# Weights by order of need, a filled block ahead, and the second tile's relative products behind the second job

### What is the reference?

```python
x = x + 0.5 * ffn(layernorm(x))
x = x + attn(layernorm(x))
x = x + 0.5 * ffn(layernorm(x))

def ffn(x):                      # 8 experts of 352, a shared one of 192, top 2
    scores = softmax(x @ gate_w.T); comb = the two highest scores, else 0
    y = sum(comb[:, e:e+1] * ((silu(x @ w1[e]) * (x @ w3[e])) @ w2[e]) for e in range(8))
    return y + (silu(x @ sw1) * (x @ sw3)) @ sw2

def attn(x):                     # b, n, d = 4, 512, 128
    q, k, v = split(x @ qkv_w.T + qkv_b)
    logits = q @ k.T / sqrt(8)
    pos[i, j] = q[i] . rel_emb[h, j - i + 99]   # -1e8 where |j - i| > 99
    return softmax(logits + pos) @ v @ proj_w.T + proj_b
```

### Which lines change?

It does five things. (1) The first weights come in smaller parts, and the two up matrices of a part stand side by side and come in one transfer instead of two; all loads are issued by SyncE in another order, the identity and the small constants among them, and the own rows later. (2) A block of th is filled with ones, and TensorE multiplies it 12 times at the start and twice after the first norm. (3) The splits of the weights are put at fixed rounds behind the activation of the round; GpSimd makes both low parts of the first two parts; the gates are made after unit 1 instead of unit 0. (4) Pieces 8 to 15 move out of job 1 to the boundary behind it, in place of warming transposes, three ahead of the transposes back and five behind them, into three banks of their own, and all eight are copied by ScalarE. (5) The load of the Exp table moves behind the q and k projections. The cut diff:

```diff
@@ -73,12 +73,12 @@
 UNIT_AT = [sum(ROWS[:u]) for u in range(NU + 1)]
 WUP = UNIT_AT[-1]
 
-PARTS = [(0, 1), (1, 4), (4, 7), (7, 10), (10, 13), (13, 16), (16, 20), (20, NU)]
+PARTS = [(0, 1), (1, 2), (2, 4), (4, 7), (7, 10), (10, 13), (13, 16), (16, 20), (20, NU)]
 W2_PARTS = [(0, 4), (4, 10), (10, 16), (16, NU)]
 
-GATES_AT = [0, 15, 0]
-GATING_AT = [{0: (1, 2, 3), 1: (4, 5, 6)}, {16: (1, 2), 17: (3, 4), 18: (5, 6)}, {0: (1, 2, 3), 1: (4, 5, 6)}]
-SPREAD_AT = [(4, 8), (21, NU + 5), (5, 9)]
+GATES_AT = [1, 15, 0]
+GATING_AT = [{1: (1,), 2: (2, 3, 4), 3: (5, 6)}, {16: (1, 2), 17: (3, 4), 18: (5, 6)}, {0: (1, 2, 3), 1: (4, 5, 6)}]
+SPREAD_AT = [(5, 9), (21, NU + 5), (5, 9)]
 
 
 
@@ -108,7 +108,12 @@
 KEEPS = [(0, 0, NJ), (1, 0, NJ - 1), (1, NJ - 1, NJ)]
 
 
-TH_RING, G_RING, GC_RING, DOWN_LAG, SPLIT_AHEAD = 3, 7, 4, 5, (8, 4)
+TH_RING, G_RING, GC_RING, DOWN_LAG, SPLIT_AHEAD = 3, 7, 4, 5, 3
+
+
+LOW_BY_POOL = 2
+HIGH_AT = {0: [("high", 3, 0)], 1: [("high", 3, 1)], 2: [("high", 4, 0)], 3: [("high", 4, 1)], 5: [("high", 5, 0)], 6: [("high", 5, 1)],
+           8: [("high", 6, 0)], 9: [("high", 6, 1)], 11: [("high", 7, 0)], 12: [("high", 7, 1)], 14: [("high", 8, 0)], 15: [("high", 8, 1)]}
 
 
 def spread_order():
@@ -150,9 +155,8 @@
                 if not ahead:
                     steps.append(("down", down_j, down_u))
         if j == 0:
-            steps += [("high", n, 0) for n, (a, _) in enumerate(PARTS) if a == u + SPLIT_AHEAD[0]]
-            steps += [("high", n, 1) for n, (a, _) in enumerate(PARTS) if a == u + SPLIT_AHEAD[0] - 1]
-            steps += [("low_part", n) for n, (a, _) in enumerate(PARTS) if a == u + SPLIT_AHEAD[1]]
+            steps += HIGH_AT.get(u, [])
+            steps += [("low_part", n) for n, (a, _) in enumerate(PARTS) if n > 2 and a == u + SPLIT_AHEAD]
         rounds.append(steps)
     return rounds
 
@@ -168,6 +172,7 @@
 
 DOT_BANK, TURN_BANK, O_BANK, OBACK_BANK, OTURN_BANK, OPROJ_BANK = 0, 4, (6, 7, 6), (6, 0, 1), (6, 2), (6, 3)
 LATE_FLIP_BANK, COOL_BANK = 3, 4
+LATE_PIECE_BANKS = (1, 2, 3)
 WARM = {"oback": 3, "oturn": 6, "oproj": 2, "oadd": 2, "stat": 3, "rsqrt": 5, "scale": 5, "flip": 4}
 
 
@@ -207,10 +212,9 @@
 
 def all_steps():
 
-    steps = [("function", 0)] + norm_steps(0) + [("high", 0, 0), ("high", 0, 1), ("low_part", 0)]
-    steps += [("flip", 0), ("flip_high", 0), ("flip_low", 0), ("whole", 0)]
-    steps += [("high", n, i) for n, (a, _) in enumerate(PARTS) for i in range(2) if 0 < a < SPLIT_AHEAD[0] - i]
-    steps += [("low_part", i) for i, (a, _) in enumerate(PARTS) if 0 < a < SPLIT_AHEAD[1]]
+    steps = [("function", 0), ("ones", 12, 0)] + norm_steps(0)
+    steps += [(kind, n, i) for n in range(2) for kind, i in (("high", 0), ("high", 1))] + [("low_part", 0), ("low_part", 1)]
+    steps += [("ones", 2, 1), ("flip", 0), ("flip_high", 0), ("flip_low", 0), ("high", 2, 0), ("high", 2, 1), ("low_part", 2), ("whole", 0)]
     rounds = ffn_rounds(0, 1)
 
     def put(*at):
@@ -227,16 +231,17 @@
         *[(end, ("stat", 2, t)) for t in NORMS[2]], (end, ("variance", 2)), (end + 3, ("rsqrt", 2)),
         (end + 2, ("scale", 2)), (end + 4, ("turned", 0)), (end + 5, ("proj", "afar")),
         (end + 7, ("pick", "afar", 0)), (end + 7, ("pick", "afar", 1)))
-    put(*[(end + 8 + m // 2, ("piece", m)) for m in range(2 * PAIRS)])
+    put(*[(end + 8 + m // 2, ("piece", m)) for m in range(PAIRS)])
     put((end + 12, ("proj", "halo")), (end + 16, ("pick", "halo", 0)), (end + 17, ("pick", "halo", 1)), (end + 18, ("v", 0)))
     for i in range(2 * NU, 2 * NU + DOWN_LAG):
         rounds[i].append(("warm", 1, DOT_BANK, 2 * NU - 3))
     steps += sum(rounds, [])
 
-    steps += [("drain", 1), ("function", 1), ("warm", 3, DOT_BANK), ("back", 1), ("warm", 8, DOT_BANK)]
+    steps += [("drain", 1)] + [("piece", m) for m in range(PAIRS, PAIRS + 3)] + [("back", 1)]
+    steps += [("piece", m) for m in range(PAIRS + 3, 2 * PAIRS)]
     for n, t in ((3, 0), (4, 1)):
         steps += [("add", 1, t), ("stat", n, t), ("variance", n), ("rsqrt", n)]
-    steps += [("warm", 12, DOT_BANK), ("scale", 3), ("scale", 4), ("turned", 1), ("warm", 4, DOT_BANK), ("proj", "k"), ("proj", "q"), ("warm", 9, DOT_BANK)]
+    steps += [("warm", 12, DOT_BANK), ("scale", 3), ("scale", 4), ("turned", 1), ("warm", 4, DOT_BANK), ("proj", "k"), ("proj", "q"), ("function", 1), ("warm", 9, DOT_BANK)]
     steps += [("pick", what, half) for half in range(2) for what in ("k", "q")]
     steps += head_steps()
     return steps + sum(ffn_rounds(2), []) + [("drain", 2), ("back", 2)] + [("add", 2, t) for t in JOBS[2]]
@@ -251,7 +256,7 @@
 
 
 MISC_KINDS = ("flip", "gates", "spread", "back", "turned", "proj", "pick", "v", "piece")
-MISC = [step for step in in_order(*MISC_KINDS) if step != ("flip", 5)]
+MISC = [step for step in in_order(*MISC_KINDS) if step != ("flip", 5) and not (step[0] == "piece" and step[1] >= PAIRS)]
 COMBS, JOINS, PROJS, PICKS, ADDS = (in_order(kind) for kind in ("spread", "join", "proj", "pick", "add"))
 PICK_BY_VECTOR = {"afar": 0, "halo": 1, "q": 0, "k": 1}
...
@@ -468,23 +496,38 @@
         def _(sp):
             tiles = x_d.rearrange("(t p) d -> p t d", p=P)
             sp.dma_start(x[:, HALO_TILE:NT, :], tiles[:, HALO_TILE:NT, :]).then_inc(s_x[0], 16)
-            for i, (a, b) in enumerate(PARTS):
-                if i == 3:
-                    sp.dma_start(x[:, 0:HALO_TILE, :], tiles[:, 0:HALO_TILE, :]).then_inc(s_x[1], 16)
-                c0, c1 = UNIT_AT[a], UNIT_AT[b]
-                sp.dma_start(w1[:, c0:c1], w1_d[:, c0:c1]).then_inc(s_w[i], 16)
-                sp.dma_start(w3[:, c0:c1], w3_d[:, c0:c1]).then_inc(s_w[i], 16)
-                for n, (a2, b2) in enumerate(W2_PARTS):
-                    if a2 == a:
-                        sp.dma_start(w2[:, a2:b2, :], w2_d[:, a2:b2, :]).then_inc(s_w2[n], 16)
+            sp.dma_start(ident[:], ident_d).then_inc(s_ident, 16)
+
+            def part_in(i):
+                c = slice(*(2 * UNIT_AT[u] for u in PARTS[i]))
+                sp.dma_start(band[:, c], w13_d[:, c]).then_inc(s_w[i], 16)
+
+            def w2_in(n):
+                u0, u1 = W2_PARTS[n]
+                sp.dma_start(w2[:, u0:u1, :], w2_d[:, u0:u1, :]).then_inc(s_w2[n], 16)
+
+            for i in range(3):
+                part_in(i)
+            sp.dma_start(small[:], small_d).then_inc(s_small, 16)
+            part_in(3)
+            w2_in(0)
+            part_in(4)
+            sp.dma_start(x[:, 0:HALO_TILE, :], tiles[:, 0:HALO_TILE, :]).then_inc(s_x[1], 16)
+            part_in(5)
+            w2_in(1)
+            part_in(6)
+            part_in(7)
+            w2_in(2)
+            part_in(8)
+            w2_in(3)
             sp.dma_start(sc[0].rearrange("p n k -> p (n k)"), pick_d).then_inc(s_pick_in, 16)
             sp.dma_start(rel, rel_d).then_inc(s_rel, 16)
             sp.dma_start(wide[:], wide_d).then_inc(s_wide, 16)
 
             def write_rows(n):
                 qt, j = divmod(n, NJ)
-                for copied in s_rl:
-                    sp.wait_ge(copied, n + 1)
+                for m in (2 * n, 2 * n + 1):
+                    sp.wait_ge(*copied(m))
                 sp.dma_start(rows_d[qt].rearrange("(p w) -> p w", p=P)[:, j * CHUNK:(j + 1) * CHUNK],
                              rl[:, n % ROWS_RING * CHUNK:(n % ROWS_RING + 1) * CHUNK]).then_inc(s_rows[n], 16)
 
@@ -493,8 +536,8 @@
                 for m in (n, qt * NJ + (j + 1) % NJ):
                     sp.wait_ge(s_rows[m], 16)
                 if n == 0:
-                    for split in s_wlo:
-                        sp.wait_ge(split, len(PARTS))
+                    for done in low_done(len(PARTS) - 1):
+                        sp.wait_ge(*done)
                 src = bass.AP(rows_d.tensor, rows_d.offset + qt * P * ROW + j * CHUNK + PAD - (HALO - REACH), [[ROW - 1, P], [1, CHUNK]])
                 c0 = BAND_AT[qt] + j * CHUNK
                 sp.dma_start(band[:, c0:c0 + CHUNK], src).then_inc(s_band[n], 16)
...
@@ -430,7 +450,7 @@
             if kind == "v":
                 eng.wait_ge(s_vb, i[0] + 1)
             if kind == "piece":
-                eng.wait_ge(s_rl[i[0] % 2], i[0] // 2 + 1)
+                eng.wait_ge(*copied(i[0]))
 
         def projected(what, half):
 
...
@@ -445,6 +465,14 @@
             by_vector = PICK_BY_VECTOR[what]
             before = [step for step in PICKS[:PICKS.index(("pick", what, half)) + 1] if PICK_BY_VECTOR[step[1]] == by_vector]
             return s_picked[by_vector], len(before)
+
+        def piece_bank(m):
+
+            return misc_bank("piece", m) if m < PAIRS else LATE_PIECE_BANKS[m % len(LATE_PIECE_BANKS)]
+
+        def copied(m):
+
+            return (s_rl[m % 2], m // 2 + 1) if m < PAIRS else (s_rl[0], m - PAIRS // 2 + 1)
 
         def picked_move(what, half):
             to = projected(what, half)
...
@@ -522,9 +565,12 @@
 
             nc.gpsimd.memset(v[:], 1.0).then_inc(s_ones, 1)
             def low_weights(i):
```

(73 more changed lines are left out.)

### What did one profiled run look like?

The page is one execution under the profiler, slowest core; times in us unless marked ns, Lnnn a source line. Parts: engine busy times, 40 slices in busy tenths (PEclk is TensorE's granted clock), DMA queues, the critical chain, the costliest instruction groups (busy, mean ns, idle before and its releaser), DMA issues.

```text
span 178.9 us, 3340 instructions; the slowest of 8 cores (173.3 to 178.9 us)
## 1 busy us (share of the span) xinstructions
PE 156.9 (88%) x1092; PEld 133.4 (75%) x1092; DVE 91.6 (51%) x288; ACT 86.5 (48%) x213; POOL 79.0 (44%) x109
## 2 busy tenths in 40 slices
PE   0198599999999999999709998999999989999992
PEld 0196588878888889999609877755677878999981
DVE  0443836374898458346313343888882357223321
ACT  3255256657865245576213242364666435554530
POOL 3242089849577628454303320264441103747560
PEclk9999789999999999999975999999999999999998
DMA  3899970000000000038897987700000000000000
GB/s 93 189 308 321 345 281 18 0 4 0 0 4 2 0 0 0 4 122 329 189 370 200 393 245 277 282 8 0 4 2 4 0 0 4 0 2 4 0 0 29
DMA packets 6880, 18.03 MB, mean 101 GB/s; under 512 B 848, under 2 KB 3664, under 8 KB 6736
## 3 DMA queue, kind: packets, MB, share of 16 engines
q1 hardware_dynamic: 6576, 17.71, 30.5%
q10 hardware_dynamic: 288, 0.11, 0.2%
HBM read 12.31 MB, written 5.51 MB: 100 GB/s over the span
## 4 chain that ended last, share of the span: by engine, by line
PE 73%; DMA 12%; DVE 6%; SPq 3%; ACT 2%; issue 2%; POOL 1%; DVEq 0%; ACTq 0%
PE bank L1014 18%; PE bank L977 10%; PE bank L978 9%; PE bank L981 9%; DMA rel_rows<-rl 7%; PE bank L1099 6%; DMA band<-w_in 5%; PE bank L1121 4%; PE bank L996 3%; PE bank L942 2%; PE bank L1086 2%; SPq L475 1%; PE bank L1048 1%; PE bank L1049 1%; DVE xn L608 1%
## 5 line engine op out<-in xcount | busy, mean ns | idle before, releaser
L545 POOL TENSOR_TENSOR g<-g,weight 128x256 f32<-128x256 f32 (+1 forms) x66 | 53.1, 823 | 50.6 <-DVE g L682 27.9
L977 PE MATMUL bank<-xhi,w_hi 128*128 128x256 f32 (+1 forms) x144 | 56.5, 392 | 3.6 <-DVE g L682 1.8
L682 DVE TENSOR_TENSOR g<-th,bank 128x256 f32<-128x256 f32 (+1 forms) x66 | 29.5, 454 | 39.5 <-ACT th L819 35.7
L819 ACT ACTIVATE th<-bank 128x256 f32<-128x256 f32 (+1 forms) x72 | 29.6, 412 | 39.4 <-PE bank L981 38.8
L1014 PE MATMUL bank<-g,w 128*128 128x256 f32 (+1 forms) x144 | 46.9, 414 | 0.0
L978 PE MATMUL bank<-xhi,w_lo 128*128 128x256 f32 (+1 forms) x144 | 44.7, 310 | 0.0
L981 PE MATMUL bank<-xlo,w_hi 128*128 128x256 f32 (+1 forms) x144 | 44.5, 309 | 0.0
L977 PEld LDWEIGHTS bank<-xhi,w_hi 128*128 128x128 f32 x144 | 28.6, 199 | 8.7 <-DVE g L682 2.6
L978 PEld LDWEIGHTS bank<-xhi,w_lo 128*128 128x128 f32 x144 | 28.8, 200 | 3.0 <-issue 0.2
L981 PEld LDWEIGHTS bank<-xlo,w_hi 128*128 128x128 f32 x144 | 28.7, 199 | 0.1
L1014 PEld LDWEIGHTS bank<-g,w 128*128 128x128 f32 x144 | 22.8, 192 | 1.5 <-issue 0.6
(11 more groups left out here) (103 smaller groups left out, 196.8 us busy)
## 6 DMA issues: line engine op xcount, KB each, us to landing
rel_rows<-rl SPq DMA_DIRECT2D x8, 656.0 KB, 8.1
band<-rel_rows SPq DMA_DIRECT2D x8, 656.0 KB, 6.9
band<-w_in SPq DMA_DIRECT2D x10, 192.0 KB, 6.9
sc<-pick_in SPq DMA_DIRECT2D x1, 1024.0 KB, 12.2
w<-w_in SPq DMA_DIRECT2D x2, 384.0 KB, 8.3
band<-w_in SPq DMA_DIRECT2D x2, 256.0 KB, 7.5
w<-w_in SPq DMA_DIRECT2D x1, 512.0 KB, 9.4
band<-w_in SPq DMA_DIRECT2D x2, 224.0 KB, 8.4
```

Source lines behind the costliest of these rows:

```text
L545: nc.gpsimd.tensor_tensor(gc[0:m, at, 0:w], g[0:m, n % G_RING, 0:w], weight[0:m, UNITS[u][0][0], 0:w], ALU.mult).then_inc(s_gc, 1)
L682: nc.vector.tensor_tensor(to, th[0:m, n % TH_RING, 0:w], h3, ALU.mult).then_inc(s_g, 1)
L819: nc.scalar.activation(th[0:m, n % TH_RING, 0:w], bank[0:m, b1, c1:c1 + w], ACT.Silu).then_inc(s_th, 1)
L977: mm(out, hi_w[:, cols], hi_x, start=True, stop=False)
```

### How fast was the old version?

| what | value |
|---|---|
| median of 3 runs | 179.64 us (179.6 to 179.65) |
| the profiled execution | 180.69 us |
| its span on the slowest core, core 2 | 178.9 us |
| spans of the 8 cores | 174.8, 175.9, 178.9, 174.2, 175.5, 175.4, 173.3, 176.0 us |
| TensorE busy | 156.9 us, 88% |
| VectorE, ScalarE, GpSimd busy | 91.6, 86.5, 79.0 us |
| pieces, 16 matmuls (L1065) | 6.2 us, idle before them 5.7 us |
| write of a group to DRAM, 656 KB, issue to landing | 8.1 us |
| chain that ended last | PE 73%, DMA 12% |

### Faster or slower?

New time over old: 0.949, so faster.

The changed kernel takes 170.49 us (170.12 to 172.44, 4 runs) against 179.64 us: 9.15 us less, a ratio of 0.949 with an interval of 0.940 to 0.958. A second set of runs on another chip gave 170.76 us and a ratio of 0.948 (0.944 to 0.953). Slow executions, one of the kernel with the start alone (191.48 us, two cores at a granted clock of 0.82 and 0.83) and two of the kernel before (195.78 and 181.56 us), are left out of the times and ratios. The profiled execution took 172.44 us, with spans of 165.3 to 170.4 us on the 8 cores.

The account below looks back on a forecast made before the run. TensorE was taken to be full except in two stretches paced by something else, the start and the middle. For the slowest core -5 - 8 - 1.4 + 4 = -10.4 us gave 169.5 us, range 165.5 to 174 us.

Parts of the forecast that it names:

- the largest term of the prediction: Middle of the kernel: with eight pieces, not sixteen, the ring wait and the low clock behind it should go, 8 us.
- the second job: Between the drains: 8 us from ring wait and slow clock, plus 1.4 us of products that leave the job.
- the start: Before the first drain: stalls and slow clock should go, 5 us on the slowest core, about 3.5 us on the others.
- the boundary: Behind the second job: a new wait for group 4's write, copy slipping some 3 us, clock perhaps 1 us more; 4 us lost.
- the 3 us of the prediction: At the boundary: the turned tile's copy slips some 3 us because ScalarE copies pieces 14 and 15 ahead of it.
- 2.5 us of stalls: At the start, slowest core: the ring of three banks stops TensorE for 0.7 and 1.8 us; 2.5 us to be gained.
- 2.5 us of slow clock: At the start, slowest core: matmuls of 356 columns take 0.50 us, not 0.32 us; 2.5 us to be gained.
- puts the splits behind the activations: At the start: unit 0's activation should no longer stand behind a split whose part has not landed; part of the 5 us.

Follow-up runs that it names:

- the start alone: The changed kernel with all 16 pieces and the boundary put back as before: 177.22 us against 181.11 us for the kernel before, ratio 0.976 (0.969 to 0.984).

### Why was the prediction right, and where one term was not?

**The time.** 169.5 us was predicted, in a range of 165.5 to 174 us, with a chance of 0.95 for faster; 170.49 us was measured against 179.64 us, a ratio of 0.949 (0.940 to 0.958). The main cause is the largest term of the prediction: the second job no longer waits for its ring of relative products. With only the eight pieces moved behind the job (and the Exp table load with them) the kernel took 174.0 us against 181.1 us on the same chip, 7.1 us less; with the rest of the change and all sixteen pieces left in the job it took 177.2 us. On the slowest cores the start gave 2.4 us where 5 were predicted, the second job 9.5 us where 9.4 were predicted, and the boundary took 3.4 us where 4 were predicted: 8.5 us of span (178.9 to 170.4 us) and not 10.4 us. The mechanism held in the second job and at the boundary; at the start one of two terms failed, and at the boundary two sizes were off against each other.

**The second job: right.** The prediction gave it 9.4 us on the slowest core: a wait of 5.7 us for the ring, 2.3 us of slow clock behind it and 1.4 us of products that leave the job. From the first drain to the second (a drain is ScalarE's copy of the finished sum yT at the end of a job) the slowest core had 40.0 us before and 30.5 us after; the median core went from 39.15 to 30.4 us. All 8 cores now take this stretch in 30.4 to 30.5 us, since nothing in it waits for a transfer any more. Before, TensorE waited 3.4 to 5.7 us there for a ScalarE copy that waited for a DMA write, and the granted clock fell to 0.54 behind it on the slowest core. The Trainium skill, in "TensorE: Matmul & The Clock Gate", section "HAM oscillation — how this bites in real kernels", describes this pattern, a wait for a transfer behind which TensorE starts again at its lower clock. The trace agrees: the 0.54 stands in the 5 us behind the wait, and in the kernel after, without the wait, the clock is 1.00 from 70 to 95 us.

**The boundary: right in kind, and in size partly by luck.** The prediction saw that ScalarE would stand before the last pair of copies until the write of group 4 had landed, with the turned tile behind it, and charged 4 us. The stretch from the second drain to the first score product grew from 9.1 to 12.55 us on the median core, 3.45 us. ScalarE waited 2.1 to 3.6 us and TensorE 1.3 to 2.8 us. On five of the eight cores the clock was 0.89 on average between 95 and 110 us, and the stretch took 12.5 to 13.5 us; on the three with a clock of 1.00 it took 10.5 to 11.2 us. The write took 4.1 us on the slowest core and not the 8.1 us of the page before, which is a median over writes with others in flight. With 8.1 us the slip would not have been the 3 us of the prediction either: 1.5 us to the issue, 8.1 us for the write and 0.9 us for the two copies, less the 4.5 us behind the drain at which the tile was copied before, are some 6 us (an estimate from the two traces). It was 2.0 us on the slowest core (the copy came 6.5 us behind the drain). So a write put too long and a slip put too short for it met near the measured size. Moving the last pair of pieces behind the projections took the wait away and brought the stretch to 9.45 us; that kernel reached a ratio of 0.935 (0.929 to 0.941).

**The start: the term that was too large.** The prediction took 5 us for the slowest core and 3.5 us for the others, as 2.5 us of stalls and 2.5 us of slow clock. The first drain came only 2.4 us earlier on the slowest core (63.8 to 61.4 us) and 2.5 us on the median core. The clock was right: filled by the products of ones, TensorE has its matmuls 0.16 us apart and not 0.30 us from the fourth of the first unit on. Without the filling the first drain was 1.45 us later. The stalls were wrong. The waits of TensorE for VectorE's products went, but with the clock up VectorE could not follow: from 12 to 17 us it was busy 4.2 us on the slowest core and 4.8 to 4.9 us on the others with products, splits and the steps of the gates (1.2 to 2.6 us before). TensorE now waited for its splits, 0.7 to 2.8 us ahead of unit 4 and 1.3 us on every core ahead of the last part. With the waits for the gate weights, TensorE waited for VectorE 2.7 to 4.1 us between the first unit and the first drain, where it had waited 1.0 to 2.5 us before: the stalls grew. Putting those two splits first moved the waits to the products and the gate weights and left the time as it was (170.97 against 170.76 us side by side).

On the slowest core the longest of these waits goes back further. Its chain (start, us, what):

```profile
3.63 8.02 DMA band<-w_in
...
11.68 0.51 ACT w_hi L837
12.19 0.38 ACT th L863
...
12.59 0.53 DVE g L728
...
14.27 1.07 DVE level L691
15.34 0.48 DVE w_lo L809
```

ScalarE stood 1.6 us at a split whose part had not landed (0 to 0.6 us on the other cores), and the activation of unit 1 stood behind it. The prediction had taken this for removed ("puts the splits behind the activations"), but each split still stands ahead of the activation of the next unit, and ScalarE's waits for weights went from 6.6 to 5.5 us between the two slowest cores. VectorE's gate step L691 then took 1.15 us, against 0.35 us on the seven other cores; why is not shown.

So the step that failed is "2.5 us of stalls": they were counted as gone because their releaser was moved, without adding up what VectorE had to do in the time that was left, and without asking whether the next part lands in time.

**The filled clock is not held by itself.** On the slowest core of the profile, behind the wait of 2.8 us ahead of unit 4, the matmuls took 0.50 us each between 17 and 20 us, so this core lost for 3 us the clock that the filling had gained; behind waits of 0.7 to 1.6 us the other cores kept a clock of 1.00. The Trainium skill, in "TensorE: Matmul & The Clock Gate", section "Back-to-back issue gap", gives for an isolated matmul of N columns a gap of N / 1.2 ns at the lower level and of N / 2.4 + 2.5 ns at the higher one; for 356 columns that is 297 and 151 ns, an estimate from the page's formula. The traces show 0.30 us, which agrees, and 0.16 us, a little more.

**The moved table load.** It was left out of the prediction's sum, rightly. Behind the projections the load of Exp takes 1.28 us and ends at 102.5 us on the slowest core; the next copy of ScalarE starts at 103.6 us, after a wait of 0.8 us for TensorE, and the chain that ended last runs through TensorE there. On three cores that copy comes directly behind the load, but is done before TensorE has finished the picks; so the load costs nothing where it now stands. The Trainium skill, "ScalarE: Activation LUTs", section "What ACT_TABLE_LOAD costs", gives 1283 ns for the load, as measured here, and 1380 ns of drain; here the next activation starts 0.01 us after the load (101.25 + 1.28, then 102.54 us), and the measurement decides.

### What carries over to other kernels?

When a ring in fast memory is emptied by writes to DRAM, price the wait at the slot that comes round again, together with the clock behind it: it can be worth more than its own length, and it moves with whatever pieces are moved, so look where the ring comes round in the new place. An in-order engine that copies for two consumers should serve the urgent one before it stands at a ring. And when a faster TensorE removes a stall, add up the busy time of the engines that feed it in that window before the stall is booked as a gain.

### What did the runs show that was not expected?

The write of group 4, 656 KB to DRAM, took 4.1 us from issue to landing at the boundary of the slowest core (some 3.5 to 5.0 us on the 8 cores). The DMA share had been 0.00 in the microsecond ahead of it; two reads and two more writes were issued while it ran. The write of group 3 took 8.7 us in the second job of the kernel before (issued at 84.57 us), with the write of group 2 still on its way until 85.7 us, the reads of groups 0 and 1 issued at 84.16 and 85.70 us, and the write of group 4 at 86.11 us. No run shows which of these neighbours costs the time. The write of group 3 was also issued late: its pieces had been copied by 82.8 us, but in SyncE's order the read of group 0 came first and waited until 84.16 us for the writes to land. The chain of the kernel before, core 2:

```profile
79.84 4.26 DMA rel_rows<-rl
84.17 0.41 ACT rl L895
84.57 8.73 DMA rel_rows<-rl
93.37 0.50 ACT rl L895
```

With VectorE busy 96% of a 5 us window, two orders of the same work gave nearly the same sum of TensorE's waits for it: 2.6 to 3.4 us over the 8 cores in one and 2.1 to 2.9 us in the other, and first drains 0.2 us apart.
